# Three PSUM banks for attention scores, read by the logits product in place of an SBUF copy

**Trace summary.** The page is one execution under the profiler, slowest core; times in us unless marked ns, Lnnn a source line. Parts: engine busy times, 40 slices in busy tenths (PEclk is TensorE's granted clock), DMA queues, the critical chain, the costliest instruction groups (busy, mean ns, idle before and its releaser), DMA issues.

```text
span 1356.1 us, 23994 instructions
## 1 busy us (share of the span) xinstructions
PE 1159.5 (86%) x6731; PEld 585.6 (43%) x6825; DVE 1233.0 (91%) x2105; ACT 1041.3 (77%) x1889; POOL 888.0 (65%) x993
## 2 busy tenths in 40 slices
PE   2678798989899888989999998988989998998866
PEld 1244344444444444444444444444444444444432
DVE  5678999999999999999999999999999999999561
ACT  2557788887888888787888878788887878887652
POOL 3647777666677766776776766776776766767260
PEclk9878999998999999999999999999999999999977
DMA  5000000100000010000000010000000000000000
GB/s 127 17 16 16 25 16 17 28 12 23 20 26 16 16 30 8 23 23 23 15 22 24 8 31 15 23 17 21 23 15 25 13 23 24 16 9 8 12 13 8
DMA packets 45153, 28.91 MB, mean 21 GB/s; under 512 B 10344, under 2 KB 38716, under 8 KB 45116
## 3 DMA queue, kind: packets, MB, share of 16 engines
q1 hardware_dynamic: 40464, 26.89, 7.5%
q10 hardware_dynamic: 4652, 1.57, 0.7%
HBM read 10.87 MB, written 4.98 MB: 12 GB/s over the span
## 4 chain that ended last, share of the span: by engine, by line
DVE 54%; issue 18%; PE 17%; ACT 5%; POOL 3%; DVEq 1%; SPq 1%; DMA 1%; POOLq 0%; ACTq 0%
DVE W L789 13%; DVE W L772 13%; DVE neg L793 7%; DVE neg L757 7%; DVE E L764 5%; DVE normed L822 3%; PE psJ L507 3%; PE psJ L516 2%; PE psO L461 2%; PE psS L435 2%; POOL tree L943 2%; PE psJ L393 2%; DVE rden L782 2%; DVE att L811 1%; PE psJ L501 1%
## 5 line engine op out<-in xcount | busy, mean ns | idle before, releaser
L951 POOL TENSOR_TENSOR W<-W,decay 128x512 f32<-128x512 f32 x192 | 243.8, 1270 | 209.0 <-DVE W L772 209.0
L943 POOL TENSOR_TENSOR tree<-E 128x256 f32<-128x256 f32 x192 | 204.3, 1064 | 123.2 <-ACT E L588 123.2
L772 DVE TENSOR_TENSOR_SCAN W<-E,keep 128x512 f32<-128x512 f32 x192 | 258.4, 1346 | 5.2 <-ACT E L588 5.2
L943 POOL TENSOR_TENSOR tree<-tree 128x128 f32<-128x128 f32 (+1 forms) x384 | 232.2, 605 | 30.1
L789 DVE SCALAR_TENSOR_TENSOR W<-W,raw 128x512 f32<-128x512 f32 x192 | 230.9, 1202 | 9.9 <-ACT W L610 9.9
L958 POOL TENSOR_TENSOR W<-W,rden 128x512 f32<-128x512 f32 x192 | 202.1, 1052 | 51.1 <-DVE rden L782 49.8
L435 PE MATMUL psS<-kx,kh 128*64 128x512 f32 x768 | 215.0, 639 | 17.4 <-DMA kx<-kh 2.9
L461 PEld LDWEIGHTS psO<-vx,PT 128*64 128x64 f32 x3072 | 161.3, 143 | 107.5 <-issue 99.5
L588 ACT ACTIVATE E<-E 128x512 f32<-128x512 f32 x192 | 120.8, 629 | 92.6 <-DVE E L764 91.6
L461 PE MATMUL psO<-vx,PT 128*64 128x34 f32 x3072 | 183.2, 232 | 5.1 <-ACT PT L616 2.5
L599 ACT ACTIVATE W<-W,small 128x512 f32<-128x512 f32 x192 | 138.1, 719 | 45.4 <-POOL W L958 43.1
(11 more groups left out here) (101 smaller groups left out, 1716.7 us busy)
## 6 DMA issues: line engine op xcount, KB each, us to landing
kx<-kh SPq DMA_DIRECT2D x384, 32.0 KB, 1.9
xin<-in_ctx SPq DMA_DIRECT2D x16, 256.0 KB, 2.9
xin<-in_x SPq DMA_DIRECT2D x16, 256.0 KB, 2.7
out<-outb SPq DMA_DIRECT2D x16, 256.0 KB, 2.3
kx<-in_L_xattn_w SPq DMA_DIRECT2D x4, 256.0 KB
skew<-hidden ACTq DMA_DIRECT2D x1, 768.0 KB
hT<-skew ACTq DMA_DIRECT2D x2, 384.0 KB, 5.4
kx<-in_L_xattn_kW SPq DMA_DIRECT2D x1, 192.0 KB
```

The source lines that it names most:

```text
L772: nc.vector.tensor_tensor_scan(W[t][:, ::-1], E[t][:, 1:H * S + 1][:, ::-1], keep[:, BMASK[layer]][:, ::-1], 0.0, ALU.add, ALU.mult).then_ ...
L943: nc.gpsimd.tensor_tensor(tree[k][:], src[:, :, 0:half], src[:, :, half:2 * half], ALU.add).then_inc(tree_step, 1)
L951: nc.gpsimd.tensor_tensor(W[t][:], W[t][:], decay[:, layer], ALU.mult).then_inc(decay_done, 1)
```

**Starting point.**

- time, median of 3 runs: 1357.26 us (1357.04 to 1359.8)
- span of the profiled execution: 1356.1 us
- VectorE (DVE) busy: 1233.0 us, 91%
- TensorE (PE) busy: 1159.5 us, 86%
- ScalarE (ACT) busy: 1041.3 us, 77%
- GpSimd (POOL) busy: 888.0 us, 65%
- chain that ended last, by engine: DVE 54%, issue 18%, PE 17%, ACT 5%, POOL 3%
- L789 (DVE, W from W and raw), 192 times: 230.9 us, 1202 ns each
- L594 (ACT, raw from psS), 192 times: 109.6 us, 571 ns each

**Computes.**

```python
def attention(q, k, v, src_mask, dam, zero_pad, gammas):
    scores = jnp.einsum('bhqd,bhkd->bhqk', q, k) / math.sqrt(dk)
    sc = jax.nn.softmax(jnp.where(dam[None], scores, NEG), axis=-1)
    sc = sc * smb.astype(sc.dtype) * damb.astype(sc.dtype)
    distcum = jnp.cumsum(sc, axis=-1)
    disttot = jnp.sum(sc, axis=-1, keepdims=True)
    pos = jnp.abs(jnp.arange(Ss)[None, :] - jnp.arange(Ss)[:, None])
    dist = jnp.sqrt(jnp.clip((disttot - distcum) * pos[None, None], 0.0, None))
    te = jnp.clip(jnp.exp(dist * -jax.nn.softplus(gammas)[None]), 1e-05, 100000.0)
    scores = scores * te
    scores = jnp.where(smb, scores, NEG)
    scores = jnp.where(damb, scores, NEG)
    scores = jax.nn.softmax(scores, axis=-1)
    ...
    return jnp.einsum('bhqk,bhkd->bhqd', scores, v)
```

**Modification.** The SBUF copy of the raw scores and ScalarE's instruction for it are gone. The logits product reads the scores in PSUM. There are three score banks in place of two and three dense banks in place of four, which also deals the dense jobs to banks anew. A bank of scores is written again once the logits product three tiles back is done. TensorE's scores of the next tile move to the end of its step, behind the weighted sums; on VectorE the logits product moves up, ahead of the norms, and max2 ahead of attend.

```diff
-JOB_BANKS = 4
+JOB_BANKS = 3
+S_BANKS = 3
...
+def bank_of(layer, t):
+    return (layer * TB + t) % S_BANKS
+def tiles_until(i, r):
+    layer, c, t = at_step(r)
+    if not isinstance(i, int):
+        return tile_no(i, layer, c, t) + 1
+    first = FIRST_ROUND * STEPS
+    while i * STEPS + r >= first:
+        layer, c, t = at_step(r)
+        if exists(i, c):
+            return tile_no(i, layer, c, t) + 1
+        r -= S_BANKS
+    return 0
...
-        psS = [... for n in range(2)]
+        psS = [... for n in range(S_BANKS)]
-        raw = [sb(f"raw{n}", [P, H * S]) for n in range(TB)]
...
             def scores(i, layer, c, t):
-                n = tile_no(i, layer, c, t)
-                after(pe, raw_done, n + 1 - 2)
+                dst = psS[bank_of(layer, t)]
+                after(pe, logits_done, tiles_until(i, layer * TB + t + (c + (layer == 2)) * STEPS - S_BANKS))
...
 # TensorE's step
                 jobs(i, PARTS * r)
                 stage(i, r, 3, logitsT)
                 jobs(i, PARTS * r + 1)
-                stage(i, r, -1, scores)
                 stage(i, r, 0, causal)
                 jobs(i, PARTS * r + 2)
                 stage(i, r, 3, weighted)
+                stage(i, r, -1, scores)
...
 # ScalarE
-            def keep_raw(i, layer, c, t):
-                n = tile_no(i, layer, c, t)
-                act.wait_ge(causal_ready, n + 1)
-                after(act, logits_done, n + 1 - TB)
-                nc.scalar.copy(raw[t][:], psS[t % 2][:]).then_inc(raw_done, 1)
...
-                stage(i, r, 1, keep_raw)
...
 # VectorE, logits
-                dve.wait_ge(raw_done, n + 1)
-                nc.vector.scalar_tensor_tensor(W[t][:], W[t][:], TE_MIN, raw[t][:], ALU.max, ALU.mult)...
+                dve.wait_ge(causal_ready, n + 1)
+                nc.vector.scalar_tensor_tensor(W[t][:], W[t][:], TE_MIN, psS[bank_of(layer, t)][:], ALU.max, ALU.mult)...
...
 # VectorE's step
                 stage(i, r, 1, rden1_of)
+                stage(i, r, 2, logits)
                 norms(i, PARTS * r, 2, scale)
                 stage(i, r, 4, rden2_of)
                 norms(i, PARTS * r + 1, 2, scale)
                 norms(i, PARTS * r, 2, affine)
                 norms(i, PARTS * r + 1, 2, affine)
+                stage(i, r, 2, max2)
                 stage(i, r, 4, attend)
-                stage(i, r, 2, logits)
-                stage(i, r, 2, max2)
                 stage(i, r, 2, shift2)
```

More of the change, by code:

```diff
@@ L195, in sem @@
             return stack.enter_context(nc.semaphore(name))
-        psS = [stack.enter_context(nc.psum_tensor(f"psS{n}", [P, TOK], F32)) for n in range(2)]
+        psS = [stack.enter_context(nc.psum_tensor(f"psS{n}", [P, TOK], F32)) for n in range(S_BANKS)]
         psT = stack.enter_context(nc.psum_tensor("psT", [P, TOK], F32))
@@ L282, in build @@
         causal_ready = sem("causal_ready")
-        raw_done = sem("raw_done")
         tree_step = sem("tree_step")
@@ L412, in _ @@
                     pe.wait_ge(wT_done, 4)
-                transposes(psJ[3] if not n else psJ[0], [w1n[:, n, c, :] for c in range(FC)], wT_ready)
+                transposes(psS[0] if not n else psJ[0], [w1n[:, n, c, :] for c in range(FC)], wT_ready)
             for n in range(2):
@@ L431, in scores @@
                         pe.wait_ge(mask_ready, BT * (layer + 1))
-                nc.tensor.matmul(psS[t % 2][:], identb[:], mask_bias[:, layer], start=True, stop=False, skip_group_check=True)
+                nc.tensor.matmul(dst[:], identb[:], mask_bias[:, layer], start=True, stop=False, skip_group_check=True)
                 for b in range(BT):
                     tok = slice((t * BT + b) * S, (t * BT + b + 1) * S)
-                    last = nc.tensor.matmul(psS[t % 2][b * S:(b + 1) * S, :], kh[:, layer, tok], kx[layer][:, :, tok],
+                    last = nc.tensor.matmul(dst[b * S:(b + 1) * S, :], kh[:, layer, tok], kx[layer][:, :, tok],
                                             start=False, stop=True, skip_group_check=True)
@@ L442, in causal @@
                 pe.wait_ge(shift1_done, n + 1)
-                nc.tensor.matmul(psS[t % 2][:], identb[:], causal_bias[:, BMASK[layer]], start=False, stop=True,
+                nc.tensor.matmul(psS[bank_of(layer, t)][:], identb[:], causal_bias[:, BMASK[layer]], start=False, stop=True,
                                  skip_group_check=True).then_inc(causal_ready, 1)
@@ L574, in _ @@
                        (kWT[:].rearrange("p l d -> p (l d)"), psJ[0][:, 0:L * D]), (vWT[:].rearrange("p l d -> p (l d)"), psJ[1][:, 0:L * D]),
-                       (oWT[:].rearrange("p l d -> p (l d)"), psJ[2][:, 0:L * D]), (w1T[:, 0], psJ[3][:]), (w1T[:, 1], psJ[0][:]),
+                       (oWT[:].rearrange("p l d -> p (l d)"), psJ[2][:, 0:L * D]), (w1T[:, 0], psS[0][:]), (w1T[:, 1], psJ[0][:]),
                        (w2T[:, 0].rearrange("p c d -> p (c d)"), psJ[1][:]), (w2T[:, 1].rearrange("p c d -> p (c d)"), psJ[2][:])]
@@ L756, in max1 @@
                 dve.wait_ge(scores_ready, tile_no(i, layer, c, t) + 1)
-                nc.vector.tensor_reduce(neg1[:, t], per_head(psS[t % 2][:]), AX_X, ALU.max, negate=True).then_inc(max1_done, 1)
+                nc.vector.tensor_reduce(neg1[:, t], per_head(psS[bank_of(layer, t)][:]), AX_X, ALU.max, negate=True).then_inc(max1_done, 1)
             def shift1(i, layer, c, t):
@@ L763, in shift1 @@
                 after(dve, tree_step, over(n - TB, 1))
-                nc.vector.tensor_tensor(per_head(E[t][:, 0:H * S]), per_head(psS[t % 2][:]), over_keys(neg1[:, t]),
+                nc.vector.tensor_tensor(per_head(E[t][:, 0:H * S]), per_head(psS[bank_of(layer, t)][:]), over_keys(neg1[:, t]),
                                         ALU.add).then_inc(shift1_done, 1)
@@ L787, in logits @@
                 dve.wait_ge(te_done, n + 1)
-                dve.wait_ge(raw_done, n + 1)
-                nc.vector.scalar_tensor_tensor(W[t][:], W[t][:], TE_MIN, raw[t][:], ALU.max, ALU.mult).then_inc(logits_done, 1)
+                dve.wait_ge(causal_ready, n + 1)
+                nc.vector.scalar_tensor_tensor(W[t][:], W[t][:], TE_MIN, psS[bank_of(layer, t)][:], ALU.max, ALU.mult).then_inc(logits_done, 1)
             def max2(i, layer, c, t):
```

**Effect.** The edit cost 12.2% of the run time.

The changed kernel takes 1524.14 us (median of 4 runs, 1520.75 to 1529.37) against 1358.53 us in the same comparison: a ratio of 1.1224, 95% interval 1.1201 to 1.1247. It is 166 us slower. The profiled execution has a span of 1521.9 us.

The account below looks back on a forecast made before the run. VectorE, busy 98%, was taken to bound the kernel, TensorE close behind at 91%. Terms -0.5 + 0.4 + 0.3 gave +0.2 us a tile, 38 us over 192 tiles: 1393 us, range 1315 to 1435.

Parts of the forecast that it names:

- 0.5 us less VectorE work a tile: VectorE's logits product, reading one operand in PSUM, falls from 1215 to 706 ns: 96 us if nothing else bound.
- A wait of 0.4 us nearly every step: Before max1, VectorE waits for late scores: 2.1 us of its work after attend against TensorE's 2.5 us.
- 0.3 us a tile: Estimated cost of TensorE's lost lead: uneven steps make VectorE and TensorE wait in turn, partly through three dense banks.
- Some of it from three dense banks: An unspecified part of the 0.3 us a tile comes from three dense banks in place of four.
- The way to the other side: TensorE's products overlap, uneven steps cost nothing, norms fill the wait: half the saving stays, 1309 us; faster had chance 0.34.

**Why the prediction was wrong.**

The direction was right and the size was not: 1393 us was forecast, 38 us (a sum of 0.2 us a tile) more than before at 192 tiles, and 166 us more were measured, outside the range of 1315 to 1435 us. The step that failed is the price of the late scores: the wait of 0.4 us a tile, forecast for VectorE before it can begin the next tile, measured 1.25.

**The main cause.** The scores of the next tile were moved to the end of TensorE's step, behind the step's last dense products and the weighted sums, which wait for VectorE work of the same step: many dense products for a norm, the weighted sums for attend (VectorE's scaling of the last weighted sums, which frees their PSUM bank). VectorE's max1 of the next step, the row maximum of the scores, waits for those scores. In the changed kernel VectorE idles 168 us of 1000 there, 1.25 us a tile, where it idled 0.5 us of 1000 before. VectorE's groups, 200 to 1200 us, before and after (behind the last bar: the idle time ahead, and what ended most of it):

```profile
L757 DVE TENSOR_REDUCE neg<-psS 128x8 f32<-128x512 f32 x155 | 102.3, 660 | 0.5 <-PE psS L435 0.5
L768 DVE TENSOR_REDUCE neg<-psS 128x8 f32<-128x512 f32 x134 | 92.5, 691 | 168.1 <-PE psS L453 167.4
```

With TensorE's order alone put back the changed kernel took 1413.4 us instead of 1524.1: 111 of the 166 us. VectorE's order, which lets attend and the norms' products come later, feeds the same loop: put back alone it gave 85 us, put back beside TensorE's order it gave nothing (1413.3 us). The remaining 56 us are three dense banks in place of four (30 us when done alone in the kernel before) and the read from PSUM itself (the other 26 to 28: with both orders of before the kernel took 1385.2 us with three dense banks and the copy, and 1413.3 us with three dense banks and the read). With the orders of before the read does not pay even by itself: the weight loads for the next scores then wait 0.85 us a tile for the logits product to give the score bank free.

**"0.5 us less VectorE work a tile."** Right: 6.32 to 5.79 us a tile. The row that it rested on, a product with one operand in PSUM at 706 ns, was a good guide; the product itself took 638 ns over the run.

**"A wait of 0.4 us nearly every step."** The mechanism was right, the size was the failing term. The prediction put only the weighted sums and the scores (2.5 us with two semaphores) into the loop from the end of attend to max1, against 2.1 us of VectorE work. The dense products stand in it as well: they wait for a norm on VectorE and then run ahead of weighted sums and scores. Over the 134 tiles from 200 to 1200 us of the changed kernel's trace, the weighted sums start 1.46 us after attend's end in the mean, and in 1.21 of these TensorE does dense products (0.04 are idle); from their start to the scores' end it takes 2.38 more. That is 3.84 us in place of 2.5. VectorE's side, from attend's end to the scan's, takes 2.64 in place of 2.1, and the difference, 1.20, is nearly all of the 1.25. In the timeline of the changed kernel, TensorE waits 1.98 us for a norm's product before a variance product (L522), does that, a key product and the causal product (L461), and starts the weighted sums 0.52 us after attend's end; VectorE idles 1.08 us:

```profile
699.89 1.12 PE L522 MATMUL psJ<-square,average 128*128 128x512 f32 x2 [1.98 <-DVE normed L833]
...
700.85 1.02 PE L499 MATMUL psJ<-xT,kWT 128*128 128x512 f32 x2
...
701.21 0.28 DVE L822 TENSOR_TENSOR att<-psO,rden 128x128 f32<-128x128 f32 x1
...
702.01 0.91 PE L479 MATMUL psO<-vx,PT 128*64 128x34 f32 x16
...
703.18 1.08 PE L453 MATMUL psS<-kx,kh 128*64 128x512 f32 x4
...
704.30 0.69 DVE L768 TENSOR_REDUCE neg<-psS 128x8 f32<-128x512 f32 x1 [1.08 <-PE psS L453]
```

**"0.3 us a tile" for the lost lead and the banks.** Far too small. Wait and lost lead together were forecast at 0.7 us a tile and measured at 1.52: 1.25 before max1, and 0.27 more of other idle time on VectorE ((1000 - 775.4 - 168.1)/134 = 0.42 against 0.15 before), most of it for ScalarE's rstd and for exp1. With -0.53 of work that makes the +0.99 us a tile between 6.47 and 7.46. An estimate from mean busy shares hides that a list executed in order loses its idle time where the partner is late and cannot use it later. "Some of it from three dense banks" was true, and underrated: three dense banks cost 30 us alone in the kernel before, and 46 on top of the late scores.

**What the prediction left out: TensorE's clock.** It took TensorE's products at their speed of before. Behind some stretches with waits the granted clock fell. Windows of the changed kernel:

```profile
702.00:709.00 7.00, 4.01 (x29) 1.90 (x28) 5.90 (x13) 5.43 (x9) 3.83 (x5) 0.99 0.16 38
709.00:717.00 8.00, 8.00 (x34) 4.08 (x34) 5.00 (x11) 2.70 (x5) 2.31 (x2) 0.58 0.06 20
```

TensorE was busy 4.01 of 7 us, and in the next 8 us it was busy throughout at a mean clock of 0.58, that is mostly at the 1.2 GHz level in place of 2.4. The tile's weighted sums and scores took longer accordingly:

```profile
709.59 1.52 PE L479 MATMUL psO<-vx,PT 128*64 128x34 f32 x16
...
711.04 0.61 PE L450 MATMUL psS<-mask_bias,identb 128*128 128x512 bf16 x1
...
711.58 1.98 PE L453 MATMUL psS<-kx,kh 128*64 128x512 f32 x4
...
713.61 0.69 DVE L768 TENSOR_REDUCE neg<-psS 128x8 f32<-128x512 f32 x1 [3.00 <-PE psS L453]
```

From the start of the weighted sums to the end of the scores it is 3.97 us here and 2.25 us one tile earlier, and VectorE idles 3.00 us instead of 1.08. Not every such stretch was followed by a lower clock: from 696 to 702 us TensorE was busy 4.02 of 6 us, and the next 7 us had 0.99. Over 200 to 1200 us the mean granted clock is 0.94 against 0.98 before, and TensorE is busy 6.31 us a tile (845.1/134) against 5.85 (903.8/154.5) for the same products. In the stretch from weighted sums to scores the low clock adds little in the mean: 2.38 us against 2.24 in 122 of the 134 tiles. The Trainium skill, Perfetto Trace Analysis, section Matmul Optimizations, says that "it's important that matmuls execute back-to-back in batches", since the engine scales its power with use; this trace agrees in the one place shown, by the 0.58 behind a stretch at 57% busy. No run separated the clock's share of the loss from the waits that bring it about.

**The way to the other side** (half of the saving stays, 1309 us) had no support: no variant of the changed kernel, in any order, came under 1413 us.

**What to carry to other kernels.**

When two engines run lists in order and feed each other in both directions, find for every hand-over how much of the consumer's step lies between it and the next hand-over back, and put into that loop everything that stands ahead of it in the producer's list, the odd jobs too. A shorter instruction on the busiest engine can be worth nothing if the same edit spends the other engine's lead: here VectorE had 0.53 us less to do a tile and the tile took 0.99 us longer. Where a copy frees the producer's bank early, the copy may be the cheaper way: with equal orders and dense banks the kernel with it took 1385.2 us and the one without 1413.3. Holding data in PSUM until a late reader takes it is paid with the bank: count what the held bank and the bank taken from others make wait before counting the copy that is saved.

**What the runs showed of the hardware.**

The logits product of two 128 x 512 f32 operands took 1202 ns with both in SBUF (672 at the least, 1329 in the median, 1534 at the most) and 638 ns with the second in PSUM, 632 to 689 in all 192: the median halved and the spread went. That the first goes with what runs beside it is seen in the kernel before with VectorE's new order alone, where only the places of the logits product and max2 in VectorE's list changed. VectorE's groups, 200 to 1200 us:

```profile
L772 DVE TENSOR_TENSOR_SCAN W<-E,keep 128x512 f32<-128x512 f32 x153 | 239.1, 1563 | 1.6 <-ACT E L588 1.6
L789 DVE SCALAR_TENSOR_TENSOR W<-W,raw 128x512 f32<-128x512 f32 x153 | 127.1, 831 | 45.2 <-ACT W L610 45.2
```

The product fell from 1216 to 831 ns, the scan rose from 1340 to 1563, and GpSimd's product of W and rden from 1042 to 1248. By the traces, GpSimd was at work during 1112 of the product's 1216 ns, and during 554 of the 831; during 406 of the scan's 1340 ns, and 1131 of the 1563. Beside the product that reads PSUM it was at work during 423 of 637 ns, and none of these products took over 689. The Trainium skill, SBUF — State Buffer, section Who interferes with whom, states that a VectorE instruction with two SBUF inputs contends with a GpSimd instruction that reads SBUF, and one with a single SBUF input, outside the two-port modes, does not; these durations agree.
